# Local attention with a mixture of experts on one core: order of the first transfers, and more buffers in the expert stage

## What was changed

In the start of the attention stage, the loop's first pass now issues the second quad's keys before it gathers the first quad's second value half, and the third quad's x is loaded at the end of that pass. In the expert stage there are seven weight buffers instead of five, six row buffers instead of four and four buffers of finished rows instead of three. `Hh`, `Hl` and `zrow` now lie in memory that the attention stage has finished with (`Q4`, `PT`), and weights are loaded three slots further ahead, rows two.

```diff
-WBUFS, XBUFS, DBUFS, ZROWS, HBUFS = 5, 4, 6, 3, 3
+WBUFS, XBUFS, DBUFS, ZROWS, HBUFS = 7, 6, 6, 4, 3
...
-        Hh, Hl = (late(HBUFS * FC * NT // 2, "p (b c t) -> p b c t", FP16, b=HBUFS, c=FC) for n in range(2))
+        halves = Q4[:, :, :, :].rearrange("p b g c -> p (b g c)")
+        Hh, Hl = (halves[:, n * HBUFS * FC * NT:(n + 1) * HBUFS * FC * NT].rearrange("p (b c t) -> p b c t", b=HBUFS, c=FC) for n in range(2))
...
-        zrow = after_attention[:, XBUFS * NH * ROW:XBUFS * NH * ROW + ZROWS * NH * D].rearrange("p (b n d) -> p b n d", b=ZROWS, n=NH)
+        zrow = PT[:, :, :, :, :].rearrange("p b a j q -> p (b a j q)")[:, 0:ZROWS * NH * D].rearrange("p (b n d) -> p b n d", b=ZROWS, n=NH)
...
             spread_v(0, 1)
-            gather_v(0, 1)
-            load_x(2)
             for g in range(QUADS):
                 spread_k(g + 1)
-                if g:
-                    gather_v(g, 1)
+                gather_v(g, 1)
                 spread_q(g + 1)
...
+                if g == 0:
+                    load_x(2)
                 load_x(g + 3)
...
             load_weights(1)
-            for s in range(1, 3):
+            for s in range(1, 4):
                 load_rows(s)
+                load_weights(s + 1)
+            load_rows(4)
             for s in range(SLOTS):
-                load_rows(s + 3)
-                load_weights(s + 2)
+                load_rows(s + 5)
+                load_weights(s + 5)
```

## What the kernel has to compute

```python
x = layernorm(x + attention(x))        # x: 32 x 256 x 128, 16 heads of 8,
                                       # causal, window of 32 keys, softmax
def ffn(x):                            # 8 experts, F = 512, top 2 of 8
    xf = x.reshape(-1, d)
    logits = xf @ gate_w
    top_w, top_idx = jax.lax.top_k(logits, 2)
    top_w = softmax(top_w)
    combine = zeros((t, 8)).at[arange(t)[:, None], top_idx].add(top_w)
    h = gelu(einsum('td,edf->tef', xf, w1) + b1)
    y = einsum('tef,efd->ted', h, w2) + b2
    return einsum('ted,te->td', y, combine)
x = layernorm(x + ffn(x))
```

## Baseline

| quantity | value |
|---|---|
| median of 3 runs | 640.16 us (640.06 to 641.31) |
| profiled execution, its own time | 642.9 us |
| its span | 641.1 us |
| busy: PE, PEld, DVE, ACT, POOL | 563.0, 417.3, 478.0, 390.7, 346.7 us |
| 40 to 60 us: PE busy, granted clock | 19.66 us of 20, 0.91 |
| 375 to 400 us: PE busy, clock, DMA | 25.00 us of 25, 1.00, 271 GB/s |
| one load of a slot's weights, of a slot's rows | 546 KB, 132 KB |

### Profiler output for the unedited kernel

One profiled execution on the slowest core, in us unless ns is written; L12 is line 12 of the kernel. 1 busy time (PEld: TensorE's weight loads), 2 busy tenths in 40 slices (PEclk: granted clock), 3 DMA queues, 4 the chain that ended last, 5 costly groups with the idle time before them and its releaser, 6 DMA issues.

```text
span 641.1 us, 26221 instructions
## 1 busy us (share of the span) xinstructions
PE 563.0 (88%) x10193; PEld 417.3 (65%) x10193; DVE 478.0 (75%) x1462; ACT 390.7 (61%) x918; POOL 346.7 (54%) x354
## 2 busy tenths in 40 slices
PE   4889999898999999989770799999999999983995
PEld 2556665565666656655540699999999999971331
DVE  8545787776878689876887588888888888852664
ACT  3446666565676657656441577777777777741675
POOL 9300115334454445677565077667667666773774
PEclk9889999999999999989985699999999999995998
DMA  3866668687777667766423687878788887826683
GB/s 88 157 135 128 144 138 184 154 175 161 154 155 185 177 163 165 167 169 138 102 75 107 222 275 261 283 270 274 274 277 279 273 272 264 277 95 217 208 264 100
DMA packets 126817, 121.90 MB, mean 190 GB/s; under 512 B 46865, under 2 KB 105300, under 8 KB 126694
## 3 DMA queue, kind: packets, MB, share of 16 engines
q1 hardware_dynamic: 116374, 102.28, 57.4%
q0 software_dynamic: 8640, 17.06, 9.9%
q10 hardware_dynamic: 1680, 0.87, 0.6%
HBM read 40.68 MB, written 28.12 MB: 107 GB/s over the span
## 4 chain that ended last, share of the span: by engine, by line
PE 60%; issue 9%; POOL 9%; DMA 9%; SPq 6%; DVE 5%; ACT 1%; POOLq 0%; ACTq 0%; DVEq 0%
PE pO L1316 10%; PE pT L1203 9%; PE pO L1222 6%; PE pS L1302 5%; PE pS L1193 5%; PE pT L1302 5%; PE pS L1209 4%; POOL zs L637 4%; DMA VB<-vwin 3%; PE pC L1140 3%; PE pC L1154 3%; PE pM L1233 2%; POOL area L646 2%; SPq L448 2%; POOL area L652 2%
## 5 line engine op out<-in xcount | busy, mean ns | idle before, releaser
L637 POOL DMA_INDIRECT zs<-E,dst x142 | 150.5, 1060 | 82.4 <-DVE dst L1096 34.0
L613 POOL DMA_INDIRECT xs<-Y,pos x128 | 124.9, 976 | 126.1 <-PE pS L1193 90.2
L715 ACT COPY PT<-pT 128x512 f32<-128x512 f32 x128 | 74.7, 585 | 83.1 <-PE pT L1203 79.1
L1316 PE MATMUL pO<-area 128*128 128x128 f16 x1704 | 110.6, 219 | 0.0
L1316 PEld LDWEIGHTS pO<-area 128*128 128x128 f16 x1704 | 101.1, 98 | 0.8
L869 DVE TENSOR_REDUCE nmax<-pS 128x8 bf16<-128x512 f32 x128 | 87.5, 684 | 9.0 <-PE pS L1193 8.6
L1091 DVE SCALAR_TENSOR_TENSOR area<-VB,area 128x1024 f16<-128x1024 f32 x71 | 87.0, 1225 | 2.4
L1203 PE MATMUL pT<-ident,E 128*128 128x128 f32 x512 | 86.4, 292 | 2.3 <-issue 2.3
L1222 PEld LDWEIGHTS pO<-VB,PT 128*32 128x32 f32 x4096 | 46.1, 113 | 57.7 <-issue 52.5
L721 ACT ACTIVATE E<-pS 128x512 f32<-128x512 f32 x128 | 76.9, 603 | 2.6 <-PE pS L1209 2.6
L1089 DVE TENSOR_SCALAR area<-VB 128x1024 f16<-128x1024 f32 x71 | 49.8, 701 | 22.5 <-ACT VB L782 22.4
(11 more groups left out here) (191 smaller groups left out, 1008.6 us busy)
## 6 DMA issues: line engine op xcount, KB each, us to landing
area<-wall SPq DMA_DIRECT2D x71, 546.0 KB
E<-xs SPq DMA_DIRECT2D x71, 132.0 KB
VB<-vwin SPq DMA_DIRECT2D x64, 144.0 KB
area<-zs SPq DMA_DIRECT2D x16, 512.0 KB, 4.3
area<-k_nat SPq DMA_DIRECT2D x90, 64.0 KB
Q<-q_nat SPq DMA_DIRECT2D x45, 128.0 KB
vwin<-v_nat SPq DMA_DIRECT2D x32, 144.0 KB
xT<-xT_in_dram SPq DMA_DIRECT2D x16, 256.0 KB
```

What stands on the lines that cost most here:

```text
L613: nc.gpsimd.indirect_dma_start(xs, bass.IndirectOffsetOnAxis(ap=pos[:, c, t:t + 1], axis=0), Y[:, t, 0:ROW], None).then_inc(rows_out[t % B ...
L637: nc.gpsimd.indirect_dma_start(zs, bass.IndirectOffsetOnAxis(ap=dst[:, u, n:n + 1], axis=0), zrow[:, v, n, :], None, bounds_check=TOPK * T ...
L1316: last = nc.tensor.matmul(o, hp[:, v, c, n * P:(n + 1) * P], wts2[:, part, c, :], start=False, stop=(c == FC - 1 and part == 0 and hp is Hl))
```

## Expected

The prediction took TensorE to bound the kernel in both changed places; its terms, +1.9 +1.9 -0.9 -1.3 = +1.6 us, gave 641.7 us, 8 times in 10 between 638.0 and 644.2.

## On the chip

Run time went up by 1.3%.

The changed kernel takes 649.83 us at the median of 10 runs; beside it, on the same chips, the kernel before takes 641.44 us, also at the median of 10. The ratio is 1.0129, with a 95% interval from 1.0085 to 1.0172: slower by 1.3%, some 8 us. The level moved from one set of runs to the next (the kernel before had medians of 641.44, 648.03 and 644.34 us in the three sets of this study), so kernels are compared by ratio to the kernel before in their own set. Medians are over all executions of a kernel, while ratios and intervals leave out those more than 1.5% above the fastest execution of the same kernel. The profiled execution took 647.4 us with a span of 645.6 us, against 642.9 and 641.1 us before; it shows 4.5 us of the difference.

What follows compares the result with a forecast made beforehand.

Steps and rivals of the forecast that it cites:

- the gains set against it: Expert stage: about 0.9 us from deeper buffers and 1.3 us from the scatter queue ending one scatter earlier.
- these 2.56 us should go: Attention start: the second quad's first scores lose their 2.56 us wait for queries, as SyncE's issues move up about 2.8 us.
- turned x at 45.2 us, the projection +1.9 us: Attention start: third quad's turned x, issued about 41.4, lands at 45.2; its key projection starts 1.9 us later than before.
- +1.9 us at its start: Expert stage start: the second slot's 546 KB of weights goes ahead of the third slot's rows, costing 1.9 us.
- -0.9 us in the middle: Expert stage, later slots: deeper buffers win about 0.9 us of TensorE's waits for rows, with the weight loads' share.
- -1.3 us at the end: Expert stage end: the scatter queue may end one scatter earlier, winning 1.3 us.

## Review

### Why the prediction was wrong

It gave 641.7 us and a range to 644.2 us. The kernel became 1.3% slower, which is about 648.4 us on the predicted basis (640.16 times 1.0129). The direction, slower, was the likeliest side of the forecast, and the load that causes most of it was named; but that term was set at 1.9 us, where the trace shows 4.3 us at the projection that waits for the load and 5.7 us at the next one. Of the gains set against it one came, in the expert stage, and its cost at the start used it up.

**The main cause: the third quad's turned x is loaded at the end of the loop's first pass and comes too late.** TensorE needs it for the third quad's key projection. In the changed kernel SyncE issued the load at 43.12 us instead of 28.80, and the projection started at 47.56 us instead of 43.28, after a wait of 2.94 us; the other 1.3 us went before it, as the second quad's first scores and their matmuls ran at the lower clock (4.25 us of work up to that wait, before 2.94). Moving this load alone in the kernel before cost 1.05% (interval 0.55 to 1.56%). Putting it back alone in the changed kernel left 0.41% (0.02 to 0.80%) of the 1.29%. With the keys ahead of the value gather and x early, no loss was measured (ratio 0.9992, 0.9933 to 1.0052).

**The step that failed first: "these 2.56 us should go".** The prediction took the 2.56 us that TensorE waits for the second quad's queries as won, because SyncE's later issues move up by 2.8 us. They did move up (the value store went out at 33.10, not 35.97), and the queries' wait did vanish. But the second half of the first quad's values, now gathered behind six key transfers, was late: issued by 29.22 us, it held TensorE for 2.00 us until 37.69. The second quad's scores began at 40.37 us, before at 40.34. Nothing was won. The prediction put at nothing, without a word, what a place behind 384 KB of keys (six times 64 KB) does to this gather's landing; in the kernel before it was issued at 27.49 us, and the same matmuls ran at 35.63 without a wait. All four kernels with that gather behind the keys make TensorE stop for it (2.00, 2.96, 1.52 and 2.65 us), and none of the four with it ahead of them does. The Trainium skill, "DMA: Bandwidth & Descriptors", section "Queues, rings and completion order", says that each DMA engine takes the descriptors of a ring in their order; the trace agrees, in that the same gather landed in time ahead of the keys and 8.5 us after its issue's end behind them. An earlier issue did not always bring the queries earlier either: with the keys first and turned x right behind the gather, they were issued by 33.25 us and landed at 41.92, where the kernel before issued them by 35.92 and had them at 40.34.

**The step that was mis-sized: turned x at 45.2 us, the projection +1.9 us.** It was 47.56 us, +4.3 us. TensorE reached the projection at 44.62 us and not at the 40.7 foretold, for the stop just told and the lower clock behind it. The second quad's value gather went out at 40.59, not 38.8, since the store before it took 7.5 us to land and not the 5.6 us read from before, so turned x was issued at 43.12, not 41.4. It released the projection 4.4 us after its issue, where 3.8 had been assumed.

**A term that was left out: the clock behind a wait.** After the stop for values that ended at 37.69 us TensorE's granted clock stood at 0.50 from 40 to 52 us in the changed kernel, where the kernel before had 0.75 and 0.82 to 48 us and 1.00 from 48. The first four transposes of the second quad took 1.12 us (at 40.91), in the kernel before 0.66 us (at 40.68). From the third key projection to the fourth TensorE hardly stopped in either kernel, and took 19.88 us at a mean clock of 0.87, before 18.42 us at 0.94. So the delay grew from 4.3 us at the third key projection to 5.7 us at the fourth (67.44 against 61.70). With the x load alone moved, TensorE waited 4.84 us and ran at 0.50 from 48 to 56 us, took 21.50 us for that stretch at 0.78, and the fourth projection stood 7.1 us late; with the changed kernel's x put back early it took 17.37 us at 1.00. The Trainium skill, "TensorE: Matmul & The Clock Gate", part 1, says that the array's clock goes down when the engine was not busy and has only the two levels 1.2 and 2.4 GHz; the transposes, 1.12 us against 0.66, and the granted clock of 0.50 behind the stops agree.

**The expert stage.** Foretold was +1.9 us at its start, -0.9 us in the middle, -1.3 us at the end. The start cost 1.4 us (5.38 us from the first to the third slot's rows, before 4.01), and this was shown to be the place of the weights: with the rows issued first it was 3.96 us. The prediction took the 1.9 us from the transfer of a slot's weights, 546 KB, and called them the second slot's; it is the third slot's that newly stand there. What they cost was mostly SyncE's turn and not their transfer: from the issue of the second slot's rows to that of the third's it now takes 2.72 us, before 1.55, so 1.2 of the 1.4 us, while the rows released TensorE 2.5 us after their issue, before 2.3. From the seventh slot to the last matmul 1.3 us were won: of the slots from the eighth on, 12 took 3.02 to 3.48 us in the kernel before, and all took 2.98 or 2.99 us in the changed one. That is the gain foretold as 0.9 us for fewer waits. The last scatter, foretold one scatter earlier, started 6.1 us after the last w2 matmul, before 6.2: nothing. The fourth buffer of finished rows did take away ScalarE's one wait of 1.92 us for a scatter, but GpSimd issues the last scatters back to back, and so it moved nothing. In sum the stage from its first rows to its last w2 matmul took 220.1 us, before 219.9; the slots that already ran at 2.98 or 2.99 us gain nothing from seven, six and four buffers, as foretold.

**What stays open.** The profiled execution shows 4.5 us of the loss, the timed median 8 us. Timed, the expert part alone cost 0.46% (0.02 to 0.90%), some 3 us, and 0.27% (-0.09 to 0.63%) with rows first; single traces place 0.1 us of it in that stage. With x early in the changed kernel 0.41% was left, about as much as the expert part alone. Yet the medians of all executions give the expert part alone 646.5 us beside 648.03 of the kernel before, 0.2% faster, where they leave the loss of the whole change (649.83 beside 641.44) and of the x load alone (654.90 beside 648.03) as it stands. So whether the deeper buffers cost some tenths of a per cent or nothing could not be told. The same medians give the changed first transfers alone only 0.3% of loss (650.15 beside 648.03), against 0.81% by the ratio; how the loss divides between late x and the rest is known no better than that. What sets off the clock's fall after one stop and not as long after another was not tried. The middle of the attention stage took from 227.2 to 238.4 us in eight single traces without a change of its code, which is larger than anything in dispute.

### What to carry to other kernels

Before a load is moved back in an in-order issue queue, find its consumer's place in the engine's own program: the load must leave by that time less its landing under load, here 4.4 us and more, and every wait ahead of it in the queue is now ahead of the load. A wait taken away is won only if nothing later in the same stretch waits for a transfer that the move has pushed back. And where a wait lasts a few microseconds on TensorE, the half clock behind it belongs in the sum: here it added 1.5 us to 4.3.

### What the runs showed of the hardware

The same gather of 288 KB (two transfers of 144 KB) made no matmul wait when it was issued at 27.5 us ahead of six key transfers. Issued at 27.9 us behind them, it released TensorE at 37.69 us. The six carry only 64 KB each. From 20 to 40 us the DMA engines' busy share was 0.96 at 124 GB/s in the changed kernel and 0.83 at 150 GB/s in the kernel before, where the expert stage of the changed kernel (400 to 450 us) moved 285 GB/s at 0.84. Small packets alone do not explain the first difference, as there were about as many under 512 B in both (2312 and 2343 from 20 to 40 us); no run here shows what does. A transfer's wait in such a queue is not to be read from its bytes.

Over a stretch in which TensorE hardly stood still, its time followed the granted clock: the same work took 17.37 us at 1.00, 18.42 at 0.94, 19.88 at 0.87 and 21.50 at 0.78.
